# A transformer layer on eight cores: the second norm of the first tokens moves into the last head pair

## The chip, the cores and the metric

The kernel runs on the 8 cores of one Trainium2 chip. Each core computes one batch element (2048 tokens) from start to end, and the cores exchange nothing. The metric is the time of one execution on the device in microseconds, that of the slowest core.

## The reference

With eight sequences x of 2048 tokens by 1024 columns:

```
x = x + attention(layernorm(x))         # 16 heads of 64, causal, no output projection
x = x + ffn(layernorm(x))

ffn(x):  h = bit_linear(x, w1)          # 1024 -> 4096
         h = silu(depthwise_conv1d(h))  # 3 taps along the tokens
         return bit_linear(h, w2)       # 4096 -> 1024

bit_linear(x, w): per token  xq = round(x * 127 / max|x|) * max|x| / 127
                  per matrix wq = clip(round(w / mean|w|), -1, 1) * mean|w|
                  return xq @ wq.T
```

The second layernorm and the rounding of its result per token stand between attention and the FFN. The weights' mean has to be known before their rounding.

## The kernel before

**Stages.** Every engine has its own instruction stream, written out by hand; only semaphores tie the streams together. First comes the first norm with the V projection and the first head pair's Q and K (to about 134 us). Then come eight head pairs of attention. A pair is 40 units (UN); a unit is one tile of 128 keys against a tile of up to 512 queries, two heads at once: scores on TensorE (L678), exponent on ScalarE (L898), a mask on GpSimd for the diagonal units (L464), and the product with V on TensorE some units later (L697). A slot is a unit's number; slot s of pair hp is where each stream places its side work. TensorE projects the next pair's Q and K at slots with s % 10 in 0, 2, 5, 7 (L621), VectorE copies them out at s % 10 = 3 and 8 (L1067), and divides a finished query tile by its sum at s = 7, 15, 27 and at 3 of the next pair (`normalize_ctx`, L1113 and L1121). TensorE can't start the next query tile's product with V before that (`v_epi`, L690). GpSimd adds the tile to the residual x1, which stays on chip (L475).

**Weight steps.** VectorE also prepares the FFN's weights during attention, in 64 steps of 128 x 2048 elements (`weight_step`, L1127): steps 0 to 31 sum absolute values (one reduce, L1132), steps 32 to 63 scale, clip and round (three instructions, L1141, L1144, L1147) into `t8s`, which SyncE stores to DRAM (L363). A step's weights, 1 MB, come through the two buffers of `wbuf`: the load for step k goes out when step k-2 is done (L329). In each pair eight steps stand at s = 4, 9, 14, ..., 39. So pairs 0 to 3 sum, and pairs 4 to 7 round.

**From attention to the FFN.** In the last pair GpSimd writes x1 to DRAM in four pieces of 2 MB as its query tiles are finished (`spill_x1`, L482). Every engine then waits in `attention_over` (L298) for the whole of attention, for all weight stores and for all four spills. After it SyncE reads tokens 0 to 383 of x1 back in three tiles of 128 (L376), and for these three: VectorE takes mean, variance, max and min (`stats`, L1233 to L1238) and per-token factors (`spread`, `factors`); ScalarE scales (L946); GpSimd makes the bf16 integers (L544); TensorE transposes (L762); ScalarE copies into `xqT` (L983). Then the first matmul of the FFN starts (`first`, L778), with the loads of w1 (L383). For each of four columns of hidden rows, ScalarE applies two taps (L959, L963), VectorE the third (L1293), and GpSimd adds (L553). The rest of the FFN goes over 8 groups of 256 tokens, 8 blocks each; the tokens of group G+1 are normed in group G.

**Memory.** The FFN's tensors lie over attention's, so each of them may be written only when what lies under it is dead.

Of the kernel before, what the change touches and what calls it, by code (L numbers as in the profile page):

```python
# [7 lines left out]
F32 = mybir.dt.float32  # L8
# [7 lines left out]
S = 2048  # L16
D = 1024
# [36 lines left out]
def build_program():  # L54
# [23 lines left out]
    with es:  # L78
# [16 lines left out]
        d_x1s = sem("d_x1s")  # L95
# [81 lines left out]
        nrm = sb("nrm", [1, 16], F32)  # L177

        esA = ExitStack()
        x1 = sb("x1", [128, NT * D], F32, esA)  # L180
        ln1T = sb("ln1T", [128, 8 * S], BF16, esA)
        vaug = sb("vaug", [128, NT * H * VW], BF16, esA)
        qT = sb("qT", [128, 2 * S], BF16, esA)
        kT = sb("kT", [128, 2 * S], BF16, esA)
        wqkst = sb("wqkst", [128, D], F32, esA)
        wqkb = sb("wqkb", [128, 2 * 2 * D], BF16, esA)
        wbuf = sb("wbuf", [128, 2 * 2048], F32, esA)
        t1s = sb("t1s", [128, 2048], F16, esA)
        t8s = sb("t8s", [128, 2 * 2048], F8, esA)
        sqb = sb("sqb", [128, 1024], BF16, esA)  # L190
# [31 lines left out]
        xqf = sb("xqf", [128, 2 * D], F16, esB)  # L222
        xqs = sb("xqs", [128, 2 * D], BF16, esB)
# [19 lines left out]
        STEPS = {4: 0, 9: 1, 14: 2, 19: 3, 24: 4, 29: 5, 34: 6, 39: 7}  # L243
# [54 lines left out]
        def attention_over(e):  # L298
# [6 lines left out]
            e.wait_ge(d_x1s, 16 * 4)  # L305
            e.wait_ge(d_wo[0], 16 * 16)
            e.wait_ge(d_wo[1], 16 * 16)

        @block.sync
        def _(e):  # L310
# [54 lines left out]
            for k in range(NSTEP):  # L365
                load_w(k)
                if k >= 34:
                    store_t(k - 34)
            store_t(30)
            store_t(31)  # L370
            attention_over(e)

            def load_x1t(st):
                if st >= 3:
                    e.wait_ge(a_xqf, st - 2)
                e.dma_start(out=x1t[:, (st % 3) * D:(st % 3 + 1) * D],  # L376
                            in_=x1scr[128 * st:128 * (st + 1), :]
                            ).then_inc(d_x1t[st % 3], 16)

            def load_w1(q):  # L380
# [5 lines left out]
                ).then_inc(d_w1[q % 3], 16)  # L386

# [25 lines left out]
            for G in range(NGRP + 2):
                for b in range(8):
# [11 lines left out]
                    if b in (6, 7) and 2 * G + b - 1 < NT:  # L426
                        load_x1t(2 * G + b - 1)
# [1026 lines left out]
```

## Time and profile before

| | |
|---|---|
| median of three runs | 1148.9 us (1148.81 to 1149.4) |
| the profiled execution's own time | 1148.41 us |
| its span on the slowest core, core 2 | 1146.9 us |
| spans of the eight cores | 1137.3 to 1146.9 us |
| busy: TensorE, VectorE, ScalarE, GpSimd | 80%, 75%, 61%, 54% |

The span is the time from a core's first to its last instruction. The execution's own time is 1.5 us longer than its span. Busy shares are means over stages that differ; the rows below are of single stages. Pair numbers go from 0 to 7, and the times of their bounds are those at which ScalarE begins a pair's exponents. In the answers psM, psS and so on are the program's tiles; `[6.27 <-DMA t2scr<-t8s]` means that the engine sat idle for 6.27 us before this instruction and that the named transfer was the last to release it. A wait for two semaphores is put down to the one that came last.

### The profile page before, as it was taken

Reading aid. Unit: us, or ns where it says so; the run is one execution under the profiler, and the core shown is the slowest. Engines: PE = TensorE matmul, PEld = TensorE weight load, DVE = VectorE, ACT = ScalarE, POOL = GpSimd, SP = SyncE. Lnnn points to the kernel's source line nnn. Section 1 sums busy time; section 2 is a strip of 40 time slices with the busy share of each in tenths; the row PEclk is TensorE's granted clock in tenths of the full one; section 3 lists DMA queues with packets and bytes.
Section 4 is the critical chain, followed back from the end, with each engine's and each line's share of the span. In section 5 each row is a group of like instructions: output and inputs, shape, how many; then the busy total and the mean of one; then the engine's idle time right before and its main releaser. Section 6 shows DMA issues by size and latency. Waiting matters only on the chain.

```text
span 1146.9 us, 23144 instructions; the slowest of 8 cores (1137.3 to 1146.9 us)
## 1 busy us (share of the span) xinstructions
PE 913.8 (80%) x7340; PEld 542.4 (47%) x7340; DVE 863.4 (75%) x1293; ACT 696.7 (61%) x1100; POOL 614.9 (54%) x524
## 2 busy tenths in 40 slices
PE   1599899999979788762177568888979888989898
PEld 0244355555544344431055455565646555566443
DVE  3364367777678988843468989999999999998871
ACT  2433388888857677662279676666657675765400
POOL 1100357567576766732135484756748485676670
PEclk9999999999989899756589789999999999999999
DMA  7820066566656666696563132322324233223111
GB/s 245 267 100 1 11 248 203 204 225 217 222 179 198 207 208 193 227 305 232 181 223 129 56 111 73 130 97 78 124 90 148 93 116 104 96 91 110 44 50 73
DMA packets 39462, 169.45 MB, mean 148 GB/s; under 512 B 4913, under 2 KB 5042, under 8 KB 30642
## 3 DMA queue, kind: packets, MB, share of 16 engines
q1 hardware_dynamic: 34930, 151.21, 39.2%
q0 software_dynamic: 4416, 16.78, 4.5%
q8 instruction: 63, 1.03, 0.4%
q14 instruction: 53, 0.43, 0.1%
HBM read 142.80 MB, written 25.17 MB: 146 GB/s over the span
## 4 chain that ended last, share of the span: by engine, by line
PE 30%; DVE 26%; issue 14%; POOL 12%; DMA 9%; ACT 6%; SPq 1%; DVEq 1%; POOLq 0%; ACTq 0%
PE psO L796 6%; PE psQK L621 6%; POOL hs L560 5%; PE psV L604 4%; PE psS L678 4%; DVE amx L1312 4%; DVE hs L1293 4%; PE psPV L697 4%; POOL hs L553 3%; DMA t2scr<-t8s 3%; PE psM L778 3%; DVE t1s L1141 2%; DMA t1scr<-t8s 2%; ACT PT L898 2%; DVE t1s L1144 2%
## 5 line engine op out<-in xcount | busy, mean ns | idle before, releaser
L898 ACT ACTIVATE PT<-psS,nbias 128x1024 bf16<-128x1024 f32 (+1 forms) x320 | 297.3, 984 | 76.3 <-PE psS L678 72.2
L778 PE MATMUL psM<-xqT,w1b 128*128 128x258 bf16 x2048 | 253.1, 285 | 53.0 <-DVE hs L1293 51.6
L553 POOL TENSOR_TENSOR hs<-hs,tb 128x1024 f32<-128x1024 f32 x64 | 161.0, 2516 | 198.1 <-DVE hs L1293 198.1
L778 PEld LDWEIGHTS psM<-xqT,w1b 128*128 128x128 fp8e4 x2048 | 205.0, 101 | 103.0 <-issue 65.3
L959 ACT ACTIVATE hs<-psM,convb_s,convw_s 128x256 f32<-128x256 f32 x256 | 145.0, 566 | 113.6 <-PE psM L778 109.7
L560 POOL TENSOR_TENSOR hs<-hs,srow 128x1024 f32<-128x1024 f32 x64 | 160.1, 2514 | 11.4 <-ACT srow L977 11.4
L697 PE MATMUL psPV<-vaug,PT 128*128 128x65 bf16 x2176 | 116.6, 200 | 29.5 <-POOL PT L464 15.8
L678 PE MATMUL psS<-qT,kT 64*128 64x512 bf16 (+3 forms) x640 | 121.6, 377 | 22.0 <-ACT PT L898 19.1
L697 PEld LDWEIGHTS psPV<-vaug,PT 128*128 128x128 bf16 x2176 | 93.0, 101 | 91.1 <-issue 71.1
L621 PE MATMUL psQK<-ln1T,wqkb 128*128 128x512 bf16 x480 | 130.4, 398 | 4.6 <-DVE qT L1067 3.5
L464 POOL TENSOR_TENSOR PT<-PT,mask_s 128x256 bf16<-128x256 bf16 x128 | 96.2, 767 | 57.2 <-ACT PT L898 55.6
L1293 DVE SCALAR_TENSOR_TENSOR hs<-psM,convw_s,hs 128x256 f32<-128x256 f32 x256 | 107.4, 474 | 20.6 <-ACT tb L963 20.0
L963 ACT ACTIVATE tb<-psM,convw_s 128x256 f32<-128x256 f32 x256 | 120.2, 469 | 0.0
L796 PE MATMUL psO<-w2T,hqa 128*128 128x512 fp8e4 x512 | 117.0, 384 | 0.0
L796 PE MATMUL psO<-w2T,hqb 128*128 128x512 fp8e4 x512 | 114.6, 379 | 0.0
L1312 DVE TENSOR_REDUCE amx<-hs 128x256 f32<-128x1024 f32 x56 | 108.8, 1942 | 4.4 <-ACT hs L970 4.4
L475 POOL TENSOR_TENSOR x<-x,ctx 128x128 f32<-128x128 f32 x128 | 72.4, 597 | 67.0 <-DVE ctx L1121 66.8
L455 POOL TENSOR_TENSOR sqb<-qT 128x512 bf16<-128x512 bf16 x32 | 36.2, 1131 | 93.4 <-DVE qT L1067 92.9
L796 PEld LDWEIGHTS psO<-w2T,hqa 128*128 128x128 f16 x512 | 50.7, 99 | 57.0 <-issue 2.8
L796 PEld LDWEIGHTS psO<-w2T,hqb 128*128 128x128 f16 x512 | 49.9, 98 | 55.8 <-issue 0.2
L1132 DVE TENSOR_REDUCE smalls<-wbuf 128x1 f32<-128x2048 f32 x32 | 72.7, 2273 | 0.0
L970 ACT ACTIVATE hs<-hs 128x1024 f32<-128x1024 f32 x64 | 67.9, 1061 | 6.8 <-POOL hs L553 6.7
(116 smaller groups left out, 1132.6 us busy)
## 6 DMA issues: line engine op xcount, KB each, us to landing
wbuf<-w1q SPq DMA_DIRECT2D x32, 1024.0 KB, 6.3
wbuf<-w2p SPq DMA_DIRECT2D x32, 1024.0 KB, 6.6
w1b<-t1scr SPq DMA_DIRECT2D x64, 512.0 KB, 3.4
x<-x SPq DMA_DIRECT2D x16, 512.0 KB, 15.8
wqkst<-wqk POOLq DMA_DIRECT2D x16, 512.0 KB, 6.2
x1scr<-x POOLq DMA_DIRECT2D x4, 2048.0 KB, 17.5
x1t<-x1scr SPq DMA_DIRECT2D x16, 512.0 KB, 4.8
x1g<-x1scr SPq DMA_DIRECT2D x16, 512.0 KB, 4.0
```

The source lines that it names most:

```text
L553: e.tensor_tensor(hs_quad(q), hs_quad(q), tb_quad(q), ALU.add).then_inc(g_add, 1)
L560: e.tensor_tensor(h4, h4, srow[:, at:at + GRP].unsqueeze(1).to_broadcast([128, 4, GRP]), ALU.mult).then_inc(g_mul, 1)
L621: inst = e.matmul(bank[:], wqkb[:, at:at + 128], ln1T[:, x0:x0 + 512], start=(kc == 0), stop=(kc == 7))
L678: inst = e.matmul(bP[:, 512 * h + 128 * j:512 * (h + 1)], kT[64 * h:64 * (h + 1), k0:k0 + 128], qT[64 * h:64 * (h + 1), q0:q0 + n], start= ...
L697: inst = e.matmul(psPV[:, 512 * h + VW * m:512 * h + VW * (m + 1)], pt_unit(u)[:, p0:p0 + 128], vaug[:, v0:v0 + VW], start=(kc == 0 and m ...
L778: inst = e.matmul(psM[j][:, 0:GRP + 2], w1b[:, at:at + 128], xqT[:, x0:x0 + GRP + 2], start=(kc == 0), stop=(kc == 7))
L796: inst = e.matmul(psO[n][:], hq_of(g)[:, at:at + 128], w2T[:, D * kc + 512 * n: D * kc + 512 * (n + 1)], start=(kc == 0), stop=(kc == 31))
L898: e.activation(out=pt_unit(u).rearrange("p (h w) -> p h w", w=512)[:, :, 128 * j:512], in_=psS[u % 2][:].rearrange("p (h w) -> p h w", w=512)[
L959: e.activation(out=hs_quad(q)[:, GRP * j:GRP * (j + 1)], in_=psM[j][:, 2:GRP + 2], func=AF.Identity, scale=convw[:, 3 * hh + 2:3 * hh + 3] ...
L963: e.activation(out=tb_quad(q)[:, GRP * j:GRP * (j + 1)], in_=psM[j][:, 0:GRP], func=AF.Identity, scale=convw[:, 3 * hh:3 * hh + 1]).then_i ...
L1293: e.scalar_tensor_tensor(sl, psM[j][:, 1:GRP + 1], convw[:, 3 * hh + 1:3 * hh + 2], sl, ALU.mult, ALU.add).then_inc(v_tap, 1)
L1312: done(e.tensor_reduce(amx[:], rows, AX.X, ALU.max, apply_absolute_value=True))
```

## The change

- `stats`, `spread`, `factors`, `rstd2`, `round_xq`, `place_xqs`, `transpose_xq` and `place_xqT` for the first three token tiles move from behind `attention_over` into pair 7, at the slots below. They read x1 where it lies on chip; tiles 3 and 4, normed in the FFN's first group, read it there too. Tiles from 5 on are read back from DRAM as before.
- Weight steps: 11, 11 and 10 in pairs 0 to 2, then 7 in each of pairs 3 to 6, and 4 in pair 7 (64 as before). So pairs 0 to 2 sum, and pairs 3 to 7 round.
- The first three w1 loads go out in pair 7; SyncE waits for the first 16 weight stores there. The load of w2T (4 MB) moves behind the scaling of tile 4, into the first group.
- `attention_over` no longer waits for the spills. SyncE waits for spills 0 and 1 before it reads tiles 5 to 7, and VectorE and SyncE wait for all four before the FFN's loop.
- Tensors are laid out anew, so that `xqT`, `w1b`, `xqf` and `xqs` lie over what is dead in pair 7. Q and K of even and odd pairs become `qkE` and `qkO`.

```diff
-        STEPS = {4: 0, 9: 1, 14: 2, 19: 3, 24: 4, 29: 5, 34: 6, 39: 7}
+        STEPS = [4, 6, 9, 14, 16, 19, 24, 26, 29, 34, 39,
+                 44, 46, 49, 54, 56, 59, 64, 66, 69, 74, 79,
+                 84, 86, 89, 94, 96, 99, 104, 109, 114, 119]
+        for hp in range(3, 7):
+            STEPS += [UN * hp + s for s in (4, 9, 14, 19, 24, 29, 34)]
+        STEPS += [UN * 7 + s for s in (1, 22, 28, 32)]
...
+        def tokens(e, st):
+            if st < 5:
+                e.wait_ge(g_x1, 4 * (NP - 1) + st // 4 + 1)
+                return x1_tile(st)
+            e.wait_ge(d_x1t[st % 3], 16 * ((st - 5) // 3 + 1))
+            return x1t[:, (st % 3) * D:(st % 3 + 1) * D]
...
-            e.wait_ge(d_x1s, 16 * 4)
             e.wait_ge(d_wo[0], 16 * 16)
             e.wait_ge(d_wo[1], 16 * 16)
+
+        def x1_spilled(e):
+            for t in range(4):
+                e.wait_ge(d_x1s[t], 16)
...
             for k in range(NSTEP):          # SyncE
                 load_w(k)
                 if k >= 34:
                     store_t(k - 34)
+                if k == 62:
+                    e.wait_ge(t_qk, 8 * NP)
+                    e.wait_ge(t_nrm, 4 * NP)
+                    e.wait_ge(d_wo[0], 16 * 8)
+                    e.wait_ge(d_wo[1], 16 * 8)
+                    for q in range(3):
+                        load_w1(q)
...
+            e.wait_ge(d_x1s[0], 16)         # SyncE, after attention_over
+            e.wait_ge(d_x1s[1], 16)
+            for st in (5, 6, 7):
                 load_x1t(st)
             load_x1g(0)
             load_x1g(1)
+            x1_spilled(e)
...
+                    if G == 0 and b == 5:
+                        e.wait_ge(a_xqf, 5)
+                        for q4 in range(4):
+                            e.dma_start(
+                                out=w2T[:, 8 * q4 * D:8 * (q4 + 1) * D],
...
+                if hp == NP - 1 and s == 6:             # GpSimd
+                    place_guards()
+                if hp == NP - 1 and s in (25, 26, 27):
+                    place_xqs(s - 25)
...
+                if hp == NP - 1 and s in (28, 31, 34):  # TensorE
+                    transpose_xq(s // 3 - 9)
...
+                if hp == NP - 1:                        # ScalarE
+                    if s == 21:
+                        rstd2(0)
+                    if s in (23, 24, 25):
+                        round_xq(0, s - 23)
+                    if s in (28, 31, 34):
+                        place_xqT(s // 3 - 9)
...
+                if hp == NP - 1 and s in (9, 12, 16):   # VectorE
+                    stats(0, s // 4 - 2)
+                if hp == NP - 1 and s == 16:
+                    spread(0)
+                if hp == NP - 1 and s == 21:
+                    factors(0)
+                if slot in STEPS:
+                    weight_step(STEPS.index(slot))
...
             attention_over(e)
+            x1_spilled(e)                               # VectorE, before the FFN's loop
```

## Rows read from the trace of the kernel before

**Rows 1.** Stages: bounds, length, busy PE, PEld, DVE, ACT, POOL, clock, DMA share, GB/s.
```profile
134.00:178.00 44.00, 41.37 (x458) 22.36 (x457) 30.42 (x47) 38.66 (x49) 26.08 (x41) 1.00 0.54 191
...
266.10:309.90 43.80, 41.19 (x466) 22.56 (x464) 32.02 (x52) 38.15 (x50) 28.57 (x47) 1.00 0.63 215
309.90:363.80 53.90, 46.42 (x472) 24.62 (x470) 41.56 (x71) 38.16 (x48) 36.95 (x47) 0.91 0.61 194
...
417.90:470.60 52.70, 44.23 (x472) 23.63 (x470) 45.70 (x68) 38.45 (x49) 36.40 (x40) 0.94 0.64 202
470.60:526.20 55.60, 36.66 (x369) 19.65 (x368) 32.58 (x43) 37.38 (x43) 30.09 (x38) 0.63 0.91 283
526.20:573.80 47.60, 3.04 (x24) 2.34 (x25) 16.37 (x33) 7.06 (x8) 6.33 (x11) 0.50 0.51 187
```

**Rows 2.** Timeline, all engines, end of attention: start, length, instruction, idle before it.
```profile
525.90 0.27 PE L697 MATMUL psPV<-vaug,PT 128*128 128x65 bf16 x2 [0.34 <-POOL PT L464]
530.61 1.29 DVE L1141 TENSOR_SCALAR t1s<-wbuf,smalls 128x2048 f16<-128x2048 f32 x1 [7.25 <-DMA t2scr<-t8s]
...
533.95 0.20 DVE L1113 RECIPROCAL recb<-psPV 128x8 f32<-128x8 f32 x1
...
535.22 1.69 POOL L475 TENSOR_TENSOR x<-x,ctx 128x128 f32<-128x128 f32 x4 [9.46 <-DVE ctx L1121]
537.45 0.81 POOL L482 DMA_DIRECT2D x1scr<-x  x1 [0.54 <-POOL x L475]
...
545.86 0.13 POOL L533 MEMSET xqT<- 128x8 bf16 x1 [7.61 <-DMA x1scr<-x]
...
550.75 0.69 DVE L1233 BATCH_NORM_STATS2 bn6b<-x1t 128x6 f32<-128x512 f32 x1 [15.68 <-DMA x1t<-x1scr]
...
564.17 2.37 ACT L946 ACTIVATE xqf<-x1t,lnc 128x1024 f16<-128x1024 f32 x2 [1.92 <-DVE lnc L1285]
...
573.82 8.63 PE L778 MATMUL psM<-xqT,w1b 128*128 128x258 bf16 x64 [1.28 <-ACT xqT L983]
...
576.84 0.48 DVE L1293 SCALAR_TENSOR_TENSOR hs<-psM,convw_s,hs 128x256 f32<-128x256 f32 x1 [12.77 <-ACT tb L963]
```

**Rows 3.** Groups by line: busy us, mean ns of one, idle before.
```profile
L1132 DVE TENSOR_REDUCE smalls<-wbuf 128x1 f32<-128x2048 f32 x32 | 72.7, 2273 | 0.0
...
L946 ACT ACTIVATE xqf<-x1t,lnc 128x1024 f16<-128x1024 f32 x16 | 19.7, 1238 | 15.6 <-DVE lnc L1285 15.2 <-POOL xqs L544 0.4
...
L983 ACT ACTIVATE xqT<-psTb 128x1024 bf16<-128x1024 bf16 x16 | 16.7, 1044 | 23.1 <-PE psTb L762 23.1
```

**Rows 4.** Timeline of VectorE in pair 2.
```profile
226.71 2.27 DVE L1132 TENSOR_REDUCE smalls<-wbuf 128x1 f32<-128x2048 f32 x1
...
229.27 0.76 DVE L1121 TENSOR_TENSOR ctx<-psPV,recb 128x256 f32<-128x256 f32 x2 [0.17 <-DVE recb L1113]
```

**Rows 5.** Timeline of TensorE: the same query tile in pair 2, then in pair 4.
```profile
230.27 0.66 PE L697 MATMUL psPV<-vaug,PT 128*128 128x65 bf16 x16
...
320.03 0.65 PE L697 MATMUL psPV<-vaug,PT 128*128 128x65 bf16 x16 [1.31 <-DVE ctx L1121]
```

**Rows 6.** Timelines of VectorE, TensorE and ScalarE in pair 7.
```profile
507.97 1.29 DVE L1141 TENSOR_SCALAR t1s<-wbuf,smalls 128x2048 f16<-128x2048 f32 x1 [4.67 <-DMA t2scr<-t8s]
...
512.59 1.04 PE L697 MATMUL psPV<-vaug,PT 128*128 128x65 bf16 x16 [5.83 <-DVE ctx L1121]
...
514.26 1.11 ACT L898 ACTIVATE PT<-psS,nbias 128x1024 bf16<-128x1024 f32 x1 [6.26 <-PE psS L678]
515.80 8.10 ACT L898 ACTIVATE PT<-psS,nbias 128x1024 bf16<-128x1024 f32 x9 [0.42 <-PE psS L678]
```

**Rows 7.** DMA views of 178 to 310, 537 to 546 and 566 to 590 us; last number: median to landing.
```profile
wbuf<-w2p SPq DMA_DIRECT2D x16, 1024.0 KB, 6.1
...
x1scr<-x POOLq DMA_DIRECT2D x1, 2048.0 KB, 8.2
...
DMA packets 1465, 7.46 MB, mean 311 GB/s; under 512 B 159, under 2 KB 159, under 8 KB 951
```

More of the change, by code:

```diff
@@ L94, in build_program @@
         d_wo = [sem("d_wo0"), sem("d_wo1")]
-        d_x1s = sem("d_x1s")
+        d_x1s = [sem(f"d_x1s{t}") for t in range(4)]
         d_w2 = sem("d_w2")
@@ L363, in store_t @@
                 e.dma_start(out=dst, in_=t8s_slot(i)).then_inc(d_wo[i % 2], 16)
[L365 to L378, printed above, removed]
             def load_w1(q):
@@ L386, in load_w1, with load_x1t @@
                 ).then_inc(d_w1[q % 3], 16)
+            for k in range(NSTEP):
+                load_w(k)
+                if k >= 34:
+                    store_t(k - 34)
+                if k == 62:
[5 more added lines that the diff above has]
+                        load_w1(q)
+            store_t(30)
+            store_t(31)
+            attention_over(e)
+            def load_x1t(st):
+                if st >= 8:
+                    e.wait_ge(a_xqf, st - 2)
+                e.dma_start(out=x1t[:, (st % 3) * D:(st % 3 + 1) * D],
+                            in_=x1scr[128 * st:128 * (st + 1), :]
+                            ).then_inc(d_x1t[st % 3], 16)
             def load_x1g(u):
@@ L563, in scale_h @@
                     ALU.mult).then_inc(g_mul, 1)
-            for st in batch(0):
-                place_xqs(st)
             for G in range(NGRP + 1):
@@ L703, in context, with transpose_xq @@
                 inst.then_inc(t_pv, 1)
+            def transpose_xq(st):
+                e.wait_ge(g_xqs, st + 1)
+                if st == 0:
+                    e.wait_ge(v_qk, 8 * NP)
+                if st >= 1:
+                    e.wait_ge(a_xqT, st)
+                for c in range(8):
+                    at = (st % 2) * D + 128 * c
+                    inst = e.transpose(psTb[:, 128 * c:128 * (c + 1)],
+                                       xqs[:, at:at + 128], idbf[:])
+                inst.then_inc(t_xqtr, 1)
             e.wait_ge(d_id, 16)
@@ L1286, in factors @@
                                     -1536.0).then_inc(v_lnc, 1)
+            e.memset(smalls[:, 7:8], 1536.0)
+            e.wait_ge(g_vones, 1)
+            for i in range(NT + 6):
+                if i < NT:
+                    moments(i)
+                if 1 <= i <= NT:
+                    shift1(i - 1)
+                if i in (6, 10, 14, 18):
+                    c = i // 4 - 1
+                    place_qk(c, 0, psQK)
+                    place_qk(c, 1, psK)
+                if i in (8, 12, 16):
+                    norm_max(i // 4 - 2)
+                if i in (9, 13, 17):
+                    norm_product(i // 4 - 2)
+                if 2 <= i <= NT + 1:
+                    place_ln(i - 2)
+                if i in (10, 14, 18):
+                    place_bias(i // 4 - 2)
+                if i >= 6:
+                    place_v(i - 6)
@@ L1288, in taps @@
+            attention_over(e)
             def taps(q):
@@ L1356, in add_out @@
                                        ALU.mult, ALU.add).then_inc(v_epi2, 1)
-            for j in range(3):
-                stats(0, j)
-            spread(0)
-            factors(0)
+            x1_spilled(e)
             for G in range(NGRP + 2):
```

243 lines of the change are left out of this document (100 added, 143 removed).

## The prediction

> **What bounds the kernel now.** I read four views in this order: the stages, the timeline of the hand-over, the timelines of single pairs, the DMA views. In the stages [rows 1] the reader is to see three kinds. The pairs that sum weights take 43.8 to 44 us, TensorE is busy for 41 of them and bounds them; VectorE has 12 us free. The pairs that round weights take 52.7 to 53.9 us, and no engine fills them: VectorE has 42 to 46, and GpSimd has risen from 28.6 to 37. These are chains through VectorE's order. Then comes the hand-over: 47.6 us from the end of the last pair to the first FFN matmul, with TensorE busy for 3. Pair 7 has no projections left, yet is as long as the others, with the DMA at 0.91 and the clock at 0.63.
>
> The timeline of the hand-over [rows 2] shows what fills it. The last product with V ends at 526.2, but VectorE, whose last weight step waits for transfers until 530.6, only then gets to the last division at 533.95. The sum into x1 ends at 536.9, the spill issued at 537.45 lands by 545.8, the read back lets VectorE begin at 550.75, statistics and factors end at 564.1, and scaling, rounding and transposes at 573.8. VectorE's first tap is at 576.84.
>
> **The hand-over, worked out.** With its last weight step at slot 32, VectorE is free when the product with V ends at 526.2. The chain to the spill's issue is that of now, without the wait: it takes 537.45 - 533.95 = 3.5 us [rows 2]. So the last spill goes out at 529.8. TensorE and ScalarE pass at about 529.1, since `xqT` and w1 are there; their first four columns of hidden rows take some 8 us at the low clock and fill the four psM banks. But then they stand: VectorE, which must take the third tap to free a bank, waits for the last spill. This is the new last wait. The spill alone took 8.2 us [rows 7], but now SyncE issues five reads of 512 KB (tiles 5 to 7, x1g 0 and 1) at the same moment. If it shares evenly, about 4.2 MB must pass before the spill is done; where transfers ran on top of each other the mean was 311 GB/s [rows 7], which gives 13.5 us. Bounds are 8.2 and 14.7 (all 4.6 MB first); I take 13. VectorE's first tap then comes at 529.8 + 13 + 0.2 = 543.0, in place of 576.84: -33.8. Its first four taps come in one go, but the next block's matmuls, which could not start, give that back but for a few tenths. I count **-34**, with bounds -39 and -31.
>
> The row for the shared case is only near by. The Trainium skill ("DMA: Bandwidth & Descriptors", Queues, rings and completion order) says that a DMA engine goes round robin, packet by packet, between the queues that have work. By that rule the spill on GpSimd's queue and the reads on SyncE's share, and the long figure holds; by the row of the lone spill the sum would be 5 us lower. No row of before shows this pair of transfers together.
>
> **Pair 7.** VectorE loses four rounding steps and gains three statistics and the factors, 564.1 - 550.75 = 13.4 us [rows 2]. A step without waits is 3.3 us (530.61 to 533.95), so four are 13.4: even. What goes are waits for the DMA: of 8 MB of weight loads 2 remain in the pair, with 1.5 MB of w1. A step stood 4.67 us for a transfer, the division behind it came late, TensorE stood 5.83 us for that and ScalarE 6.26 [rows 6]. This stall goes, since the step at slot 22 is finished before the division at 27: -6. What comes is on ScalarE, the pair's next bound: three scalings of 1.24 and three copies of 1.04 [rows 3] with two tiny ones, 7.3 us; TensorE at the low clock has about as much per unit as ScalarE, so little of it is hidden, and I let 2 us go under gaps that ScalarE has now. VectorE's `stats` at slot 9 waits for GpSimd's sum at slot 8, up to 3 us, with nothing urgent behind it. GpSimd gets three roundings and two memsets at slots where it idles, TensorE 3 transposes of 1 us where ScalarE is copying. SyncE's new waits (for projections, norms, old stores) are met by slot 2, and its load for the last step goes out at slot 22, ten units ahead. Sum -6 + 7.3 - 2 = **-1**, bounds -6 and +4. If that last load is late by 6 us, as one is now, its store is still down before VectorE's wait for the spill is over: hidden.
>
> **Pairs 4 to 6.** One rounding step fewer in each. Eight steps made these pairs about 9.5 us longer than the summing ones [rows 1], 1.2 us each: **-4** for three, bounds 0 and -7.
>
> **Pair 3.** Seven rounding steps in place of eight sums. By the same 1.2 us each: **+8**, bounds +6 and +10. This is the piece of work that the emptier pair 7 is paid for with.
>
> **Pairs 0 to 2.** Eight added sums (3, 3, 2) of 2.27 us [rows 3], 18.2 us of VectorE. It has 12 us free in each pair, so by busy time they fit. By order they don't quite. The one at s = 6 stands right before the division at s = 7. In pair 2 that division ended at 230.03 and TensorE began the product that needs it at 230.27 [rows 4, 5]: cover of 0.24. In pair 4, where the step before it is 1 us longer, TensorE stood 1.31 [rows 5]. So each of the three at s = 6 makes TensorE late by 2 us. The two at s = 26 stand before the division at 27, where I allow 0.8 of cover: 1.4 each. Those at s = 16 follow the division. Then the buffers: the load for a step goes out when the last but one is done, and takes 6.1 [rows 7] and 0.4 to issue. At s = 9 the last but one is now that at s = 4, and VectorE is there a sum, the division and two short copies later, some 4.5 us: it waits 2 us, and the copy of K behind it, at 18 and 28 in the same way, is late for the next projection by 0 to 1.6. That makes 3 x 2 + 2 x 1.4 + 5 x 1 = 14. TensorE takes part of it back, since it idles about 2.5 us a pair for ScalarE (44 - 41.4) [rows 1], and half of that can go. I count **+10**, bounds 0 (all under the free time) and +22 (18.2, and half of the eight buffer waits).
>
> **The rest.** The FFN's own course stays. SyncE's 4 MB of w2T move behind the loads of blocks 3 to 7; the load for block 8 stands behind it and has two blocks of time. If that cover were gone TensorE would wait up to 3 us; bounds 0 and +3, taken as 0. Statistics of the first group no longer wait for reads. The clock at the FFN's start is at 0.5 in both: TensorE stands between its first and second block as it stood before.
>
> **Sum:** -34 - 1 - 4 + 8 + 10 = -21. The profiled execution, 1148.4 (span 1146.9 and 1.5 around it), becomes 1127.4; it lies 0.5 below the median of the runs, so I say **1128**.
>
> **Rivals.**
> - *The free time covers the early pairs.* For it: 12 us free each, and TensorE's own waits in those pairs are short. Against it: 0.24 us of cover at slot 9. Early pairs +1 in place of +10: **1119**.
> - *The two weight buffers bind twice over.* Eleven steps through two buffers take 11 x (6.1 + 0.4 + 2.3) / 2 = 48 us, more than a pair's 44, and where two loads overlap each is slower. Then +20 in place of +10, **1138**. Against it: in the pairs of before DMA is at 0.54 to 0.63.
> - *Slower: each added sum costs a whole turn of a buffer.* The place is `wbuf_landed` on VectorE at the second and third step of each close group; a turn is 8.8 us over two buffers, 4.4 a step, and all of it lands on TensorE through the copies of Q and K. That is +35 in place of +10, **1153**. It decides from (34 + 1 + 4 - 8) / 8 = 3.9 us a step. Against it: pairs 4 to 6 carry eight longer steps at 1.2 us each.
> - *The change doesn't do what it says:* the FFN starts no sooner, since the last spill, which took longer under other traffic, gates VectorE. Even at 20 us it is there at 550, so only 7 of the 34 go: **1135**.
>
> The Trainium skill ("SBUF — State Buffer", Who interferes with whom) says that VectorE's tensor_scalar in its fast modes can hold a port that GpSimd needs, and that a reduce on trn2 never does. The trace agrees: GpSimd's busy time is 28.6 us beside eight sums and 36.4 to 37 beside eight rounding steps [rows 1]. By that rule added sums cost GpSimd nothing, as I assume, while pair 3 pays in full.
>
> **Chances.** Forecast 0.52 (its own range 1122 to 1134), free time covers 0.18, buffers bind 0.15, late spill 0.09, slower 0.06. The range that holds 8 in 10: 1114 to 1141. About 0.2% (2.3 us) is what a measurement of this kernel can tell from no change: faster 0.92, same 0.02, slower 0.06.
>
> **What would show it.** Right: VectorE's first L1293 comes some 17 us after the last product with V (50.7 now), after a wait put down to x1scr; pairs 0 and 1 at 47 to 49 us with TensorE waiting for L1121 at the second query tile; pair 3 at about 52; pair 7 within 5 us of now, with no idle time of 4 us or more on VectorE for a transfer. Wrong: pairs 0 and 1 still at 44 (then the first rival) or above 51 (the second or third), or a gap in the FFN's second group for w1 or w2T.

## Result, and the profile after

The changed kernel takes 1155.1 us (median of 12 runs, 1150.5 to 1159.2) where the kernel before takes 1149.5 on the same chips: ratio 1.0047 [1.0029, 1.0066]. It is slower by half a per cent, with 1128 forecast and 1141 as the upper end of the range. The profiled execution of after took 1157.4 us, its span on the slowest core, core 4, is 1155.8 (1143.2 to 1155.8 over the cores). Executions in which the cores of one die ran at a lower granted clock are left out of every ratio here, though not of the medians in us, and late_wait, of which two in five remain, is given by those two.

Stages of core 4 after, by the bounds of its pairs; columns as in [rows 1], to which these answer:

```profile
134.00:188.40 54.40, 42.49 (x447) 23.34 (x453) 36.74 (x50) 38.74 (x49) 25.53 (x41) 0.91 0.63 204
188.40:244.00 55.60, 43.68 (x459) 24.26 (x464) 38.48 (x55) 38.73 (x49) 28.61 (x47) 0.91 0.70 237
244.00:297.10 53.10, 46.72 (x465) 25.57 (x470) 37.34 (x60) 38.25 (x50) 28.58 (x47) 0.84 0.61 209
297.10:350.50 53.40, 44.50 (x459) 23.93 (x464) 41.17 (x65) 38.35 (x48) 36.39 (x47) 0.87 0.64 203
...
506.70:559.40 52.70, 36.70 (x396) 20.63 (x392) 32.41 (x58) 43.31 (x51) 29.17 (x42) 0.70 0.61 229
559.40:579.60 20.20, 6.08 (x32) 4.24 (x32) 0.96 (x3) 3.61 (x8) 2.71 (x6) 0.58 0.67 235
579.60:633.70 54.10, 36.38 (x256) 28.04 (x257) 38.89 (x67) 39.98 (x74) 21.75 (x10) 0.79 0.41 156
```

The hand-over did shrink as planned: from the last product with V to the first tap it is 20.2 us here, 50.7 before [rows 2]. The pairs that pay for it are the surprise: pairs 0 to 2 take 54, 56 and 53 us, not 44, and their clock is 0.84 to 0.91, not 1.00.

One core can mislead by some us, so the terms are read from means over all eight cores, from each kernel's profiled execution (us; the kernels below after are the experiments, told further on; a pair's length from ScalarE's first exponent of it to that of the next, pair 7's to its last exponent, "hand-over" from the end of the last product with V to the first tap, "G0" from there to the 33rd tap, "rest" up to the end of the core's span):

| kernel | pairs 0, 1, 2 | sum | pair 3 | pairs 4 to 6 | pair 7 | hand-over | G0 | rest | end |
|---|---|---|---|---|---|---|---|---|---|
| before | 43.3, 44.0, 44.7 | 132.0 | 43.8 | 159.5 | 52.6 | 49.3 | 49.2 | 520.5 | 1142.3 |
| after | 53.3, 54.7, 51.7 | 159.7 | 53.0 | 156.0 | 51.1 | 19.6 | 51.9 | 523.1 | 1149.0 |
| sched_only | 52.3, 54.1, 50.5 | 157.0 | 52.8 | 155.2 | 43.1 | 42.0 | 49.0 | 520.8 | 1154.3 |
| old_steps | 43.3, 44.0, 44.7 | 132.0 | 43.8 | 160.2 | 61.1 | 22.4 | 52.5 | 523.7 | 1130.1 |
| extra_sums | 47.1, 49.8, 49.5 | 146.4 | 43.8 | 161.0 | 53.0 | 49.1 | 49.2 | 520.8 | 1158.5 |
| small_loads | 46.8, 49.9, 49.9 | 146.6 | 52.8 | 155.5 | 51.2 | 20.3 | 52.4 | 523.5 | 1137.2 |
| extra_moved | 43.3, 44.0, 44.9 | 132.2 | 43.8 | 160.0 | 53.1 | 49.4 | 48.5 | 520.8 | 1143.8 |
| moved_sums | 46.4, 49.0, 49.9 | 145.3 | 53.2 | 155.0 | 51.0 | 19.4 | 52.2 | 523.3 | 1132.9 |
| small_moved | 43.3, 44.0, 44.8 | 132.1 | 53.8 | 154.8 | 50.8 | 20.8 | 54.1 | 523.4 | 1125.5 |
| late_wait | 52.0, 54.8, 50.8 | 157.6 | 53.1 | 155.3 | 51.0 | 7.2 | 50.8 | 523.5 | 1131.9 |
| spill_alone | 52.4, 54.0, 50.4 | 156.8 | 52.9 | 155.7 | 51.1 | 12.8 | 51.2 | 523.0 | 1137.0 |
| old_late | 43.3, 44.0, 44.6 | 131.9 | 43.8 | 159.6 | 60.9 | 9.3 | 52.8 | 522.5 | 1113.7 |
| split_w2 | 43.3, 44.0, 44.6 | 131.9 | 43.8 | 159.7 | 61.1 | 9.3 | 49.9 | 520.8 | 1110.7 |
| mix_late | 46.5, 46.2, 46.3 | 138.9 | 46.0 | 159.9 | 55.3 | 7.2 | 52.0 | 523.9 | 1116.8 |

After against before: pairs 0 to 2 +27.7, pair 3 +9.2, pairs 4 to 6 -3.5, pair 7 -1.5, hand-over -29.7, first group +2.7, rest +2.6; their sum is +7.5, and the ends differ by +6.7 (the last exponent and the last product with V are not the same instant). Each row is a single execution, and that has a cost in certainty: four kernels with the same early slots (after, sched_only, late_wait, spill_alone) have 159.7, 157.0, 157.6 and 156.8 us in pairs 0 to 2, so the +27.7 is +25 to +28. The six kernels at 132 us lie within 0.3.

What an early pair looks like inside. VectorE of core 4 in pair 1:

```profile
193.25 4.46 DVE L1175 TENSOR_REDUCE smalls<-wbuf 128x1 f32<-128x2048 f32 x2
197.63 0.19 DVE L1156 RECIPROCAL recb<-psPV 128x8 f32<-128x8 f32 x1
197.99 0.76 DVE L1164 TENSOR_TENSOR ctx<-psPV,recb 128x256 f32<-128x256 f32 x2 [0.17 <-DVE recb L1156]
...
201.97 2.29 DVE L1175 TENSOR_REDUCE smalls<-wbuf 128x1 f32<-128x2048 f32 x1 [2.00 <-DMA wbuf<-w1q]
...
225.50 2.29 DVE L1175 TENSOR_REDUCE smalls<-wbuf 128x1 f32<-128x2048 f32 x1 [2.63 <-DMA wbuf<-w2p]
...
228.07 0.76 DVE L1164 TENSOR_TENSOR ctx<-psPV,recb 128x256 f32<-128x256 f32 x2 [0.17 <-DVE recb L1156]
```

and its TensorE behind that:

```profile
198.90 0.65 PE L732 MATMUL psPV<-vaug,PT 128*128 128x65 bf16 x16 [1.80 <-DVE ctx L1164]
...
228.97 1.04 PE L732 MATMUL psPV<-vaug,PT 128*128 128x65 bf16 x16 [5.47 <-DVE ctx L1164]
...
231.00 1.89 PE L655 MATMUL psQK<-ln1T,wqkb 128*128 128x512 bf16 x4
```

At 193.25 two sums run back to back ahead of the division, and TensorE stands 1.80 where in pair 2 of before it stood nothing [rows 5]. At 225.50 both causes meet: the step has waited 2.63 for its load, then sums for 2.3 ahead of the division, and TensorE stands 5.47. The same 16 matmuls then take 1.04 us instead of 0.65.

### The profile page after: what moved, and what is told of

Read it like the earlier page. It is cut to its first block, busy times and chain, and to the rows that moved or that the text cites. A ratio compares the mean times of both kernels' runs of the same rounds, so it can differ in the third digit from the quotient of the medians.

```text
span 1155.8 us, 23106 instructions; the slowest of 8 cores (1143.2 to 1155.8 us)
## 1 busy us (share of the span) xinstructions
PE 923.1 (80%) x7282; PEld 551.2 (48%) x7340; DVE 857.9 (74%) x1293; ACT 697.5 (60%) x1100; POOL 612.9 (53%) x524
## 4 chain that ended last, share of the span: by engine, by line
PE 32%; DVE 24%; issue 14%; POOL 13%; DMA 10%; ACT 5%; SPq 1%; DVEq 1%; POOLq 0%; ACTq 0%
PE psO L835 7%; PE psQK L655 6%; POOL hs L596 5%; PE psS L713 5%; PE psPV L732 4%; PE psV L638 4%; DVE amx L1360 4%; PE psM L817 4%; DVE hs L1341 4%; POOL hs L589 3%; DMA wbuf<-w1q 3%; ACT PT L968 2%; POOL x L505 2%; DMA wbuf<-w2p 2%; DVE smalls L1175 2%
## 5 line engine op out<-in xcount | busy, mean ns | idle before, releaser
L817 PE MATMUL psM<-xqT,w1b 128*128 128x258 bf16 x2048 | 259.8, 290 | 70.8 <-DVE hs L1341 61.3
L817 PEld LDWEIGHTS psM<-xqT,w1b 128*128 128x128 fp8e4 x2048 | 208.7, 103 | 123.7 <-issue 82.2
L1015 ACT ACTIVATE hs<-psM,convb_s,convw_s 128x256 f32<-128x256 f32 x256 | 146.2, 571 | 138.4 <-PE psM L817 132.0
L732 PE MATMUL psPV<-vaug,PT 128*128 128x65 bf16 x2176 | 120.1, 203 | 39.9 <-DVE ctx L1164 25.8
L732 PEld LDWEIGHTS psPV<-vaug,PT 128*128 128x128 bf16 x2176 | 96.7, 103 | 102.6 <-issue 82.6
L655 PE MATMUL psQK<-ln1T,wqkb 128*128 128x512 bf16 x430 | 125.7, 415 | 9.9 <-issue 7.8
L505 POOL TENSOR_TENSOR x<-x,ctx 128x128 f32<-128x128 f32 x128 | 79.0, 647 | 78.3 <-DVE ctx L1164 78.3
L494 POOL TENSOR_TENSOR PT<-PT,mask_s 128x256 bf16<-128x256 bf16 x128 | 87.0, 693 | 59.3 <-ACT PT L968 57.9
L1175 DVE TENSOR_REDUCE smalls<-wbuf 128x1 f32<-128x2048 f32 x32 | 72.7, 2278 | 19.6 <-DMA wbuf<-w1q 10.8
L485 POOL TENSOR_TENSOR sqb<-qkE 128x512 bf16<-128x512 bf16 x32 | 35.1, 1097 | 88.5 <-DVE qkE L1110 88.4
L713 PE MATMUL psS<-qkO 64*128 64x512 bf16 (+3 forms) x320 | 63.7, 395 | 19.3 <-ACT PT L968 18.5
L835 PEld LDWEIGHTS psO<-w2T,hqa 128*128 128x128 f16 x512 | 50.7, 99 | 57.0 <-issue 2.8
L835 PEld LDWEIGHTS psO<-w2T,hqb 128*128 128x128 f16 x512 | 49.9, 98 | 55.8 <-issue 0.2
## 6 DMA issues: line engine op xcount, KB each, us to landing
x<-x SPq DMA_DIRECT2D x16, 512.0 KB, 16.2
```

The source lines that it names most:

```text
L655: inst = e.matmul(bank[:], wqkb[:, at:at + 128], ln1T[:, x0:x0 + 512], start=(kc == 0), stop=(kc == 7))
L713: inst = e.matmul(bP[:, 512 * h + 128 * j:512 * (h + 1)], qk[64 * h:64 * (h + 1), k0:k0 + 128], qk[64 * h:64 * (h + 1), q0:q0 + n], start= ...
L732: inst = e.matmul(psPV[:, 512 * h + VW * m:512 * h + VW * (m + 1)], pt_unit(u)[:, p0:p0 + 128], vaug[:, v0:v0 + VW], start=(kc == 0 and m ...
L817: inst = e.matmul(psM[j][:, 0:GRP + 2], w1b[:, at:at + 128], xqT[:, x0:x0 + GRP + 2], start=(kc == 0), stop=(kc == 7))
L835: inst = e.matmul(psO[n][:], hq_of(g)[:, at:at + 128], w2T[:, D * kc + 512 * n: D * kc + 512 * (n + 1)], start=(kc == 0), stop=(kc == 31))
L1015: e.activation(out=hs_quad(q)[:, GRP * j:GRP * (j + 1)], in_=psM[j][:, 2:GRP + 2], func=AF.Identity, scale=convw[:, 3 * hh + 2:3 * hh + 3] ...
```

## Experiments

A letter s is a slot in a pair of 40 units. A ratio is to the kernel before, measured beside it, and a time in us is a median.

**sched_only**: before, with after's slots for the weight steps and nothing else.

```diff
-        STEPS = {4: 0, 9: 1, 14: 2, 19: 3, 24: 4, 29: 5, 34: 6, 39: 7}
+        STEPS = [4, 6, 9, 14, 16, 19, 24, 26, 29, 34, 39, ...]   # after's
```

> The kernel before with the changed schedule of weight steps alone (11, 11, 10, 7, 7, 7, 7, 4), nothing moved. If the early pairs are long because of their added sums alone, and not because of anything else in the change: pairs 0 to 2 at 51 to 55 us each as in the changed kernel (44 before), pair 3 at 53, pairs 4 to 6 at 50 to 54, the hand-over 7 us shorter since VectorE's last step is earlier, and the whole at 1165 to 1175 us, slower than both kernels. If the new layout in memory or the moved norm makes the early pairs long: they stay near 44 here and the whole comes out at 1135 to 1145.

Ratio 1.011 [1.008, 1.014], 1162.9 us. Pairs 0 to 2 are at 157.0: the schedule alone carries the loss, and the early pairs cost +25 without any other part of the change. The whole is a little below the 1165 to 1175 expected: pair 7, with four steps and nothing moved into it, is 43.1 us, 9.5 shorter, which I had not counted.

**old_steps**: after, with eight steps in every pair.

```diff
-        STEPS = [4, 6, 9, 14, 16, 19, 24, 26, 29, 34, 39, ...]
+        STEPS = [UN * hp + s for hp in range(8) for s in (4, 9, 14, 19, 24, 29, 34, 39)]
```

> The changed kernel with the schedule of weight steps of before (eight in each pair). Theory: the hand-over gains 30 us and the schedule gave it all back. Then pairs 0 to 3 are at 44 us, pairs 4 to 6 at 51 to 54, pair 7 grows by some 8 to 12 us since VectorE has 13 us of statistics and factors beside eight steps, the hand-over from the last product with V to the first tap is 20 to 28 us in place of 50, and the whole is 1130 to 1142, faster than before. Rival, that pair 7 can't hold both: pair 7 grows by 25 us or more and the whole is at 1150.

Ratio 0.9887 [0.9863, 0.9911], 1139.0 us. Pairs 0 to 3 are as before to 0.1 us, pair 7 is 8.5 longer, the hand-over 2.8 longer than after's. The new work alone, without the schedule that was to make room for it, beats both kernels.

**extra_sums**: before, with eight more column sums at after's added slots, read from `ln1T`, so without any load.

```diff
+                if (hp < 3 and s in (6, 16)) or (hp < 2 and s == 26):
+                    e.tensor_reduce(smalls[:, 12:13], ln1T[:, 0:2048], AX.X, ...)
```

> The kernel before with eight more sums of 128 x 2048 on VectorE (of data that lie on chip, into a spare column), at slots 6 and 16 of pairs 0 to 2 and at 26 of pairs 0 and 1: VectorE's added time at the same places as in the changed kernel, without added loads. If the place in VectorE's order is what costs (a sum right before a division): TensorE waits for the divisions as in the changed kernel and pairs 0 to 2 grow by 20 us or more together. If the two weight buffers and the loads are what costs: pairs 0 to 2 grow by the 5 to 10 us that I had counted, or less.

Ratio 1.0114 [1.0095, 1.0132]; pairs 0 to 2 at 146.4, +14.4. That lies between the two answers that I had set (20 or more, 5 to 10): neither cause alone.

**small_loads**: after, with the loads of the first 32 steps cut to 128 x 64 elements, so that the buffers are full almost at once. The kernel leaves out the rest of each load: the sums run over stale data, and the weights' means are others.

```diff
+                if k < 32:
+                    src, dst = src[:, 0:64], dst[:, 0:64]
...
```

> The changed kernel with the first 32 loads of weights cut to 128 x 64 elements (the sums still read 128 x 2048, the rest of it stale, so the weights' mean is another). Loads then land early and carry few bytes, sums stay. If the loads (their time through two buffers, or their bytes) make the early pairs long: pairs 0 to 2 fall from 163 to under 145 us together. If VectorE's order does: they stay above 152.

Ratio 0.9938 [0.9916, 0.9959]; pairs 0 to 2 at 146.6, so 13.1 of the 27.7 go with the loads; this too is between the answers set beforehand (under 145, above 152). What is left is extra_sums to 0.2 us, closer than single executions warrant. Two causes of about equal size, one seen with the loads gone, the other with only the instructions added.

**extra_moved** and **moved_sums**: the same eight sums at s = 2, 22, 32, away from the divisions at 7, 15 and 27; the first in before, without loads and of `ln1T` again, the second in after. The edit of moved_sums:

```diff
...
-                 84, 86, 89, 94, 96, 99, 104, 109, 114, 119]
...
+            STEPS += [UN * hp + s for s in (2, 4, 9, 14, 19, 22, 24, 29, 32, 34, 39)
+                      if hp < 2 or s != 32]
```

> The kernel before with eight more sums of data on chip (no loads), at slots 2 and 22 of pairs 0 to 2 and 32 of pairs 0 and 1; with them at 6, 16 and 26 the pairs 0 to 2 grew by 14.5 us on the mean. If place decides: they grow by 0 to 5 us and the whole is within 5 us of before. If VectorE's time as such decides: 12 us or more again.

> The changed kernel with its eight added sums at slots 2, 22 and 32 in place of 6, 16 and 26: just before VectorE's waits for a projection (about 2 us idle there in the kernel before) and never right before a division. The two costs found so far are some 14.5 us for the place of the sums and 13 us for their loads, in pairs 0 to 2 together (160 us on the mean of the cores, 132 before). If place is what the first is: it falls by 9 us or more, the loads' part stays, pairs 0 to 2 are at 143 to 150 and the whole at 1140 to 1147. Rival, that any eight sums more cost this much wherever they stand: 158 to 162, the whole at 1155.

extra_moved: ratio 1.0005 [0.9995, 1.0015], pairs 0 to 2 at 132.2. Eighteen us of VectorE's work cost nothing when they stand at these slots. moved_sums: 0.9943 [0.9924, 0.9962], pairs 0 to 2 at 145.3. So the load's part stays, 13.1 again, wherever the sums stand.

What makes a slot free is not that it is "never right before a division", as my expectation for moved_sums has it. The sum at s = 2 stands right before the copy and the division of slot 3 (core 0 of extra_moved, VectorE, then TensorE):

```profile
178.38 2.27 DVE L1219 TENSOR_REDUCE smalls<-ln1T 128x1 f32<-128x2048 bf16 x1
180.57 0.68 DVE L1067 CAST qT<-psQK 128x512 bf16<-128x512 f32 x1
181.17 0.20 DVE L1113 RECIPROCAL recb<-psPV 128x8 f32<-128x8 f32 x1
```

```profile
182.54 0.59 PE L697 MATMUL psPV<-vaug,PT 128*128 128x65 bf16 x14
```

Without the added sum VectorE would have waited there for the projection that the copy reads (1.85 us in extra_sums, at its slot 3), and the product with V comes after other matmuls, with no wait. In before, too, the sum at s = 14 ends as the division of slot 15 begins (238.88 in pair 2 of core 2), and TensorE gets to the product that needs it at 241.09, without a wait. The slot has to leave cover: time between the division and the matmul that needs it.

The stages of pairs 0 to 2 say what a bad slot costs, first extra_sums (core 4), then extra_moved (core 0); columns as above:

```profile
132.30:177.80 45.50, 40.84 (x454) 22.09 (x453) 36.43 (x50) 38.33 (x48) 25.48 (x41) 1.00 0.55 182
177.80:228.90 51.10, 45.40 (x466) 24.48 (x464) 38.22 (x55) 38.54 (x50) 28.64 (x47) 0.90 0.57 188
```

```profile
134.00:178.00 44.00, 41.36 (x458) 22.32 (x457) 34.67 (x50) 38.52 (x49) 25.93 (x41) 1.00 0.57 184
178.00:222.00 44.00, 41.21 (x465) 22.41 (x464) 38.45 (x55) 38.20 (x49) 28.53 (x47) 1.00 0.63 215
```

VectorE is as busy in both (38.2 and 38.5 us in pair 1). TensorE has as many matmuls but is busy 45.4 us against 41.2, and idle 5.7 against 2.8: of the 7.1 us that the pair grew, 4.2 are the same matmuls at a lower clock and 2.9 are waiting.

**small_moved**: moved_sums with small_loads' cut.

> moved_sums (the eight added sums of pairs 0 to 2 at slots 2, 22 and 32) with the loads of the first 32 steps cut to 128 x 64 elements, as in small_loads; the sums still read whole buffers, so that the weights' means differ. Theory (place in VectorE's order and load through two buffers are two costs that add up, and there is no third): with both taken away pairs 0 to 2 take what they took before, 131 to 134 us, and the time is about 13 us below moved_sums, 1128 to 1130 us, ratio 0.983. Rival (the two overlap, or the added sums cost VectorE's time wherever they stand): pairs 0 to 2 take 138 us or more, and the time is above 1134 us.

Ratio 0.9838 [0.9814, 0.9862], 1131.1 us, pairs 0 to 2 at 132.1. With both taken away nothing is left of the 27.7: order and load are the whole of it, and 14.4 and 13.1 add up to it within the scatter. The time is 1 us above the 1128 to 1130 expected.

The steps' group by line shows where the load's part sits: idle time before the sums in moved_sums (134 to 280 us of core 1) and in small_moved (core 2).

```profile
L1176 DVE TENSOR_REDUCE smalls<-wbuf 128x1 f32<-128x2048 f32 x30 | 68.3, 2278 | 14.8 <-DMA wbuf<-w1q 7.5 <-DMA wbuf<-w2p 7.3
```

```profile
L1179 DVE TENSOR_REDUCE smalls<-wbuf 128x1 f32<-128x2048 f32 x32 | 72.7, 2275 | 0.0
```

**late_wait**: after, where VectorE waits for the spilled x1 ahead of the second group, not of the first (token tiles from 5 on are read from `x1t`, the taps don't need them).

```diff
-            x1_spilled(e)
             for G in range(NGRP + 2):
+                if G == 1:
+                    x1_spilled(e)
```

> The changed kernel with VectorE's wait for the spills put at the start of the FFN's second group, ahead of its first write over x1. If the last spill is what the hand-over ends on: from the last product with V to the first tap 6 to 9 us in place of 19 to 20, TensorE's pause of 10.5 us between its first and second block gone, the whole 10 to 14 us shorter, 1141 to 1145. Rival, that the time comes back in the first group, through the copies of w2T and w1 or TensorE's clock: the whole within 5 us of the changed kernel.

Ratio 0.9941 [0.9918, 0.9964], 1140.3 and 1143.7 us. The hand-over falls from 19.6 to 7.2. The first tap of core 4 now waits for ScalarE:

```profile
556.99 0.48 DVE L1341 SCALAR_TENSOR_TENSOR hs<-psM,convw_s,hs 128x256 f32<-128x256 f32 x1 [5.84 <-ACT tb L1019]
```

where in after it waited for the spill, with TensorE's next block behind it:

```profile
579.62 1.66 DVE L1341 SCALAR_TENSOR_TENSOR hs<-psM,convw_s,hs 128x256 f32<-128x256 f32 x4 [18.93 <-DMA x1scr<-x]
```

```profile
563.66 6.08 PE L817 MATMUL psM<-xqT,w1b 128*128 128x258 bf16 x32 [4.28 <-issue]
580.25 9.83 PE L817 MATMUL psM<-xqT,w1b 128*128 128x258 bf16 x64 [10.51 <-DVE hs L1341]
```

**spill_alone**: after, with SyncE's five reads of `x1scr` issued behind all four spills.

```diff
-            e.wait_ge(d_x1s[0], 16)
-            e.wait_ge(d_x1s[1], 16)
+            x1_spilled(e)
             for st in (5, 6, 7):
```

> The changed kernel with SyncE's five reads of x1 held back until all spills have landed. The last spill took 15 to 16 us there and 7 to 8 when it was alone in the kernel before. If it shares the transfer engines with the reads: it lands in 7 to 9 us, VectorE's first tap is 7 to 8 us earlier, and the whole is 5 to 8 us shorter (the reads are needed in the second group only). If it is slow for another reason: still 13 us or more, and no gain.

Ratio 0.9983 [0.9969, 0.9998], 1147.0 us; hand-over 12.8 us. DMA issues, the last number to landing, of after (559 to 582 us, core 4):

```profile
x1scr<-x POOLq DMA_DIRECT2D x1, 2048.0 KB, 16.4
x1t<-x1scr SPq DMA_DIRECT2D x3, 512.0 KB, 8.3
x1g<-x1scr SPq DMA_DIRECT2D x2, 512.0 KB, 13.1
```

and of spill_alone (555 to 580 us, core 5):

```profile
x1scr<-x POOLq DMA_DIRECT2D x1, 2048.0 KB, 9.2
```

The five reads beside it cost the spill 7 us (means of the cores 15.8 and 9.0).

**old_late, split_w2, mix_late**: old_steps with late_wait; the same with w2T's four loads two blocks apart; late_wait with five added sums (s = 22 and 32 only) and four rounding steps in pairs 3 and 7.

```diff
-                    if G == 0 and b == 5:
+                    if (G, b) in ((0, 5), (0, 7), (1, 1), (1, 3)):
...
-                        for q4 in range(4):
+                        for q4 in [(8 * G + b - 5) // 2]:
```

and for mix_late

```diff
+        for hp in range(3):
+            STEPS += [UN * hp + s for s in (4, 9, 14, 19, 22, 24, 29, 32, 34, 39)
+                      if hp < 2 or s != 32]
+        STEPS += [UN * 3 + s for s in (4, 9, 14, 19, 24, 29, 34)]
+        for hp in range(4, 7):
+            STEPS += [UN * hp + s for s in (4, 9, 14, 19, 24, 29, 34, 39)]
         STEPS += [UN * 7 + s for s in (1, 22, 28, 32)]
```

> Eight weight steps in each pair again (as in old_steps), and VectorE waits for the spilled x1 only ahead of the second group of the FFN instead of ahead of the first (as in late_wait). Theory (the two costs are independent): pairs 0 to 2 take 132 us, pair 7 about 61, the stretch from the last context matmul to the first tap falls from 22.4 us in old_steps to 8 to 10, and the time is old_steps less about 12 us: 1127 us, ratio 0.981. Rival (the eight steps of pair 7 reach past its end, and the second norm of the first tokens behind them is what the first tap waits for): the stretch stays at 15 us or more and the time is above 1131 us, ratio 0.985 or more.

> old_late with the four 1 MB loads of w2T issued at four places two blocks apart (blocks 5 and 7 of the first group, 1 and 3 of the second) instead of all at block 5. Theory (the w1b load issued behind the four pieces shares the chip's queues with 4 MB and lands late, which costs TensorE some 5 us once): the first group and the rest together are 2 to 5 us shorter than in old_late, ratio lower by 0.002 to 0.004. Rival (TensorE makes up such a gap, since another engine sets the pace of the FFN): no difference over 1 us.

> After with late_wait's place of the wait and other slots for the weight steps: 10, 10 and 9 column sums in pairs 0 to 2 with the added ones at slots 22 and 32 alone, three sums and four rounding steps in pair 3, eight in pairs 4 to 6, four in pair 7 as in after. Theory (an added sum at these slots costs only what its load adds, some 1.6 us each as moved_sums against extra_moved shows; the four rounding steps add 4 to 5 us in pair 3; pair 7 is 10 us shorter than with eight steps): pairs 0 to 2 take 138 to 142 us, pair 3 48 to 49, pair 7 51, and the time is 2 us below to 4 us above old_late, 1125 to 1131 us, ratio 0.979 to 0.985. Rival (two buffers carry nothing over eight loads a pair without cost of a full turn, 3.8 us each): pairs 0 to 2 take 150 us or more and the time is above 1136 us.

old_late: 0.9762 [0.9744, 0.978], 1122.6 us. Hand-over 9.3, as its theory had it; the time is 4.5 lower than forecast. split_w2: 0.9721 [0.9705, 0.9737], 1117.3 us, the fastest here, 32 us below before. mix_late: 0.9793 [0.9777, 0.9809], 1126.1 us, pairs 0 to 2 at 138.9 as expected, pair 3 at 46.0 (48 to 49 expected), but pair 7 at 55.3 and not 51, and so slower than old_late. The slots of pair 7 are after's, but pairs 6 and 7 meet otherwise: a rounding step at slot 39 and the next at slot 1, two slots on, both ahead of the division at slot 3. In core 2 the first of them waits 2.91 us for a transfer; the trace has the second one's end, the division and TensorE behind it:

```profile
488.11 1.23 DVE L1192 TENSOR_SCALAR t8s<-t1s 128x2048 fp8e4<-128x2048 f16 x1
489.26 0.20 DVE L1158 RECIPROCAL recb<-psPV 128x8 f32<-128x8 f32 x1
490.64 0.93 PE L734 MATMUL psPV<-vaug,PT 128*128 128x65 bf16 x14 [7.38 <-DVE ctx L1166]
```

Over the eight cores TensorE stands 5.7 us there, where after, with no step at slot 39, has 1.7 until GpSimd's mask. That is 4.0 of the 4.2 us, from the same two causes as in the early pairs: a late transfer and steps ahead of a division.

TensorE's first-layer matmuls from 560 to 760 us, in old_late (core 0) and in split_w2 (core 1), show what the split removed:

```profile
L812 PE MATMUL psM<-xqT,w1b 128*128 128x258 bf16 x785 | 100.9, 292 | 32.7 <-DVE hs L1336 25.4 <-DMA w1b<-t1scr 7.2
```

```profile
L812 PE MATMUL psM<-xqT,w1b 128*128 128x258 bf16 x828 | 110.2, 299 | 28.4 <-DVE hs L1336 28.4
```

The wait of 7.2 us for a block of w1 behind the 4 MB is gone; by the means, the first group is 2.9 shorter and the rest 1.7.

## Why the prediction was wrong

**Pairs 0 to 2: the step that failed, +10 forecast, +27.7 measured.** It was the sum 3 x 2 + 2 x 1.4 + 5 x 1 = 14, less a recovery of 4. TensorE in these pairs, summed over the three, means of the eight cores in us:

| kernel | busy | idle | of it until a division | until an exponent |
|---|---|---|---|---|
| before | 122.5 | 9.5 | 0.0 | 7.0 |
| after | 134.0 | 25.7 | 14.8 | 6.8 |
| extra_sums | 130.3 | 16.1 | 7.2 | 7.0 |
| small_loads | 130.6 | 16.0 | 7.2 | 6.9 |
| moved_sums | 127.9 | 17.4 | 3.1 | 6.6 |
| small_moved | 122.7 | 9.4 | 0.0 | 6.9 |

The waits are 16.2 us more in after, for the 14 forecast. The other 11.5 of the 27.7 are the same matmuls taking longer: the granted clock of the three pairs is 0.92, 0.90 and 0.88, and 1.00 in before. The forecast had put this term at nothing, and it is the largest part of the miss: of the 17.7, 11.5 are the clock, 4 the recovery and 2.2 the waits. By cause, three parts were off.

- *Order, 8.8 forecast, 14.4 measured* (extra_sums). Its waits were sized about right: TensorE is idle 6.6 us more. What was missing is the clock, 7.8. TensorE's granted clock in core 4 of after, around the stall that ends at 228.97:

```profile
218.00:224.00 6.00, 4.78 (x39) 1.95 (x36) 3.62 (x5) 5.67 (x7) 1.82 (x3) 1.00 0.95 306
224.00:229.00 5.00, 0.03 (x1) 0.06 (x2) 3.33 (x5) 0.98 (x1) 0.03 (x1) 0.83 0.85 236
229.00:231.00 2.00, 2.00 (x21) 1.46 (x21) 1.90 (x4) 0.23 (x2) 2.00 (x5) 0.50 0.85 319
231.00:234.00 3.00, 3.00 (x24) 1.60 (x22) 1.30 (x2) 1.26 (x2) 0.66 (x1) 0.50 0.43 142
234.00:237.00 3.00, 2.84 (x43) 1.76 (x42) 0.89 (x3) 2.37 (x3) 0.15 (x1) 0.99 0.77 317
```

It drops to 0.50, the lower level of 1.2 GHz, and stays there for 5 us of full work behind the stall: 2.5 us lost on top. (This stall has both causes; those of order alone are the ones of extra_sums at the end of this document.) [Rows 1] had it in sight: clock 1.00 in the summing pairs, 0.91 and 0.94 in the rounding ones, with TensorE busy 46.4 for 41.2. I read these pairs as chains and did not price the clock.

- *Load, about 5 forecast, 13.1 measured* (after against small_loads, moved_sums against extra_moved). The loads themselves were not slower: 6.0 and 6.3 us to landing in after, 6.1 before [rows 7]. The turn was: the buffer comes free only when the step two back is done, the load is issued then, and the step that needs it is now only 5 to 8 slots behind the one two back, mostly, at 1.1 us a slot, where it was 10 in before; so VectorE stands for it, 19.6 us over the 32 sums by the page of after (core 4; 16.9 as a mean of the cores), 0.0 before [rows 3]. I had counted five such waits and let the others go as hidden, and I had them reach TensorE through the copies of Q and K. In after that path is 0.1 us or less: VectorE's waits for loads come out at the divisions, where TensorE's wait is 14.8 for 7.2 with the loads cut, and at the small products of the norms (2.5 for 0.2). In moved_sums 5.0 us do go through the copies and 3.1 through divisions. Of the 13.1, 9.7 are TensorE's idle time and 3.4 the lower clock (after against small_loads); 8.0 and 5.2 by the other two kernels. That the turn makes the loads' part, and not their bytes by another way, is read from these waits; small_loads takes away both.
- *Recovery, -4 forecast:* next to none. TensorE's waits for the exponents, the idle time that I had let shrink, are 7.0 us in before and 6.6 to 7.0 in every kernel with added sums.

The sign named for this case came: pairs 0 and 1 above 51 us. The slower rival (3.9 us a sum would make the change a loss) had the right size, 27.7 / 8 = 3.5, and nearly the right time, 1153; its mechanism was only half of it. With 3.5 a sum the threshold of 3.9 is not reached: the rest is in the terms below. Its 0.06 was far too little. My argument against it, that pairs 4 to 6 carry longer steps at 1.2 us each, compared steps at the old slots with steps put right ahead of the divisions at 7 and 27. Of the old slots only s = 14 stands right ahead of one, and a sum there costs nothing.

Of the other rivals, the one by which the two buffers bind had +20; the buffers are half of the cause, but its loads that slow each other down did not come. That the free time covers the sums is true at s = 2, 22 and 32 (+0.2) and false at 6, 16 and 26. The late spill did not come: 29.7 of the 34 us went, not 7.

**Hand-over, -34 forecast, -29.7 measured.** The mechanism was right: the first tap 20.2 us after the last product with V, waiting for x1scr, 17 forecast. The spill was mis-sized: 13 us taken, 15.8 measured as a mean (16.4 in core 4). The upper bound of 14.7 was itself a slip: 2048 KB and five times 512 KB are 4.72 MB, 15.2 us at 311 GB/s. I had let spill and reads share evenly so that the spill was through before the reads; it landed last of all, after the reads at 8.3 and 13.1. That it shares was right, against the row of the lone spill. The rule of the Trainium skill ("DMA: Bandwidth & Descriptors", Queues, rings and completion order), round robin by packet between queues, goes the same way: 16.4 with the reads, 9.2 without them. But an even share between the two queues, as I had worked it out, gives 13.5, and the spill took longer than that. I also took the wait for granted, since it was there in the diff; late_wait shows that it could go one group later for nothing, -12.4.

**Pair 3, +8 forecast, +9.2 measured; pairs 4 to 6, -4 and -3.5; pair 7, -1 and -1.5.** Right, each within its bounds. (I had read the rounding pairs as 52.7 to 53.9 us long; pair 5 took 54.1, which changes nothing in the sum.) That pair 7 stayed as long as before with four steps fewer is what the forecast had: statistics, scalings and copies took the room; sched_only, without them, has 43.1, so they cost 8 us. But old_steps shows the price of leaving the steps there: 10 us in pair 7 (61.1 against 51.1) and 2.8 in the hand-over. The schedule bought 12.8 us at the end and paid 27.7 + 9.2 - 4.2 (pairs 4 to 6, 160.2 to 156.0) = 32.7 at the front.

**The rest, 0 forecast with a bound of +3, +5.3 measured** (first group 2.7, rest 2.6). The gap named beforehand came, at block 8 of the first layer in core 4:

```profile
630.72 8.52 PE L817 MATMUL psM<-xqT,w1b 128*128 128x258 bf16 x64 [5.20 <-DMA w1b<-t1scr]
```

behind the 4 MB of w2T issued at 613.28. I had given that load "two blocks of time"; it needed more. The bound of +3 was too low as well: the wait alone is 5.20 here. split_w2 takes the wait away and brings the two stages back to 49.9 and 520.8, before's 49.2 and 520.5.

The sum with the measured terms is +7.5, to the +6.7 of the mean ends. The forecast of -21 missed by 17.7 in the early pairs, 5.3 in the FFN, 4.3 in the hand-over and 1.2 in pair 3.

## What to carry to other kernels

Free time of an engine is not a place for work: eight sums cost 0 us or 14 by their slots, in the same pairs with the same busy time, so look at what is queued behind the slot and how soon another engine needs it. A load into two buffers needs its turn checked at the slots themselves: between the end of the step two back and the slot there must be room for the issue and the load, here 0.4 and 6 us. In a stage that TensorE bounds, a stall is to be priced with the time at the lower clock that follows it: here 11.5 us on top of 16.2 of waits, and a wait that a change brings should first be asked whether it can stand one stage later.

## What the runs showed of the hardware

Behind stalls as short as 1.4 to 1.8 us the granted clock was seen at the lower of its two levels, in some cores and not in others. In core 4 of extra_sums the sixteen matmuls behind a wait of 1.80 took 1.04 us, where behind one of 1.38 they took 0.65:

```profile
188.33 1.04 PE L697 MATMUL psPV<-vaug,PT 128*128 128x65 bf16 x16 [1.80 <-DVE ctx L1121]
...
214.54 0.65 PE L697 MATMUL psPV<-vaug,PT 128*128 128x65 bf16 x16 [1.38 <-DVE ctx L1121]
```

It isn't the stall's length alone. The wait of 1.80 comes in all eight cores of extra_sums, and in cores 1, 3, 4 and 6 the matmuls behind it are slow and the clock is 0.50; the wait of 1.37 in its pair 0 is followed by that in cores 0, 2 and 5; and in core 4 of after the same 1.80 (at 198.90, above) left the clock up. What decides was not found. I had expected such a drop only behind waits as long as those of pair 7.
